# Splitting the normalised input in SBUF and transposing its halves by DMA, in a fused attention and FFN kernel

## The chip, the cores and the metric

The kernel runs on one core of one Trainium2 chip. The metric is the device time of one execution in microseconds (us), the median of several runs. Before the change it is 137.29 us (three runs, 137.19 to 137.31).

## The reference

The input x has 4 batches of 1024 tokens with 128 channels, in f32. With `xn = layernorm(x)` over the channels, the result is `x + attention(xn) + ffn(xn)`.

```python
Wm_attn = W_attn + (lora_attn_A @ lora_attn_B).reshape(W_attn.shape)
xa = einsum('btc,dc->btd', xn, Wm_attn)
xa = (xa - mean) * rsqrt(var + EPS) * bn_gamma + bn_beta   # mean, var over all 4096 tokens
q, k, v = split(xa, 3); att = softmax(causal(q k^T / sqrt(128)))
y = (att v) W_proj^T, then times (W_proj + lora_proj)^T
h = gelu(einsum('btd,hd->bth', xn, ternary(W_fc)))         # 512 hidden units
out_ffn = layernorm(h) * ln_w + ln_b, times ternary(W_proj)^T
```

## The kernel before

The 4096 tokens are 32 tiles of 128, tokens on partitions. Four tiles are a group g (8 groups). Every product of f32 data is made from f16 halves: a value is a high half (its f16 rounding) plus a low half (the rest), and three f16 matmuls replace one of f32.

Each engine has its own program, and semaphores set the order between them.

*Opening.* VectorE (DVE) takes the statistics of each x tile (L607, L610), GpSimd (POOL) raises them to the power of -0.5 (L324). ScalarE (ACT, L433) and POOL (L333) write the normalised tiles into `xn_ring`, which has four slots of one group each. For each group, TensorE (PE) transposes the four f32 tiles of 128x128 into a PSUM bank (L832, banks 5 and 6 in turn) and then adds their Gram product into bank 7 (L835). ACT copies the transposed bank to `xT_hi` in f16 (`x_hi`, L438), and DVE subtracts that from the bank to make `xT_lo` (`x_low`, L584). The group is then ready for use on PE as weights or as moving data.

*FFN.* `ffn_up` (L864, L865) multiplies two tiles by the ternary weights; it waits for `xlo_done` of the group. ACT applies gelu (L447) and writes the high half (L455), DVE takes the statistics (L634), POOL subtracts to make the low half (`split_low`, L354, 128x1024 elements). The SyncE queue (SP) transposes both halves by DMA (L279) from `e_split` into `eT`, in the order k = 0, 1, 2, ..., high half then low half. PE multiplies them by the second weights (L932 and L940 for the first two pairs, then `ffn_down`, L915 to L920).

*Weights.* From the Gram product and the weights the batch statistics of the attention are formed: POOL does a chain of small operations (L390 to L399, with `split_low(4)` ahead of them), and ACT (L502), PE (L956) and DVE (L702 to L725) go on from there.

*Attention.* 19 units of up to 1024 scores: PE makes scores (L996 to L999), DVE row maxima (L751), ACT two exponentials (L533, high half in f16 and the whole in f32), POOL the low half (L354), SP the transposes, PE the product with the values (L1020 to L1029). `STREAM` is the written order in which PE, ACT and DVE go through the FFN pairs, the queries and values (`qu`) and the units (`att`).

The names and lines that matter below: `x_hi` (L436), `x_low` (L582), `ln_products` on PE (L825), `ln_block` on DVE (L600: the x_low of an earlier group stands between the statistics and L614), `ln_norm` on POOL (L319) and on ACT (L427), `transposed` on SP (L275), `high_weight_products` (L923, it waits for `w_hi` of L497, which waits for `w_centred` of L682).

On DVE the order is x_low(0), ln_block(4) with x_low(1) in it, the weight threshold and ternary weights (L591 to L598), x_low(2), ln_block(5) with x_low(3) in it, the second ternary weights, x_low(4), statistics of pair 0, L622 to L626, x_low(5), statistics of pair 1, x_low(6), statistics of pair 2, x_low(7), L682, and statistics of pair 3. On POOL the order from the last block on is L324, L326, four L333, split_low(0), w_ln (L385), split_low(1), (2), (3), w_lo (L378), L361 to L363, split_low(4), L390 to L399.

Of the kernel before, what the change touches and what calls it, by code (L numbers as in the profile page):

```python
# [6 lines left out]
F32, F16, BF16, I32 = mybir.dt.float32, mybir.dt.float16, mybir.dt.bfloat16, mybir.dt.int32  # L7
ALU = mybir.AluOpType
ACT = mybir.ActivationFunctionType
AXX = mybir.AxisListType.X  # L10

P = 128
BATCH, T, C, R, H = 4, 1024, 128, 64, 512
TOKENS = BATCH * T
NT = TOKENS // P
GT = 4
NG = NT // GT
# [37 lines left out]
LN_BLOCK_OF = [next(i for i, (a, b) in enumerate(LN_BLOCKS) if a <= GT * g < b) for g in range(NG)]  # L55
ACT_TILES = [3, 3, 3, 3, 3, 2, 2, 2]
XN_SLOTS = 4
XT_BANKS = [5, 6]
UP_BANKS = 4
PREP_BANK = 5  # L60
STREAM = ([("ffn", k) for k in range(5, 12)]
# [16 lines left out]
def block_kernel(nc, x_d, w_d, lora_d, out_d):  # L78
    x_v = x_d.rearrange("b (n p) c -> p (b n) c", p=P)
    out_v = out_d.rearrange("b (n p) c -> p (b n) c", p=P)  # L80
    with ExitStack() as ctx:
        def sb(name, shape, dt=F32):
            return ctx.enter_context(nc.sbuf_tensor(name, shape, dt))

        def sem(name):
            return ctx.enter_context(nc.semaphore(name))
# [5 lines left out]
        ident = sb("ident", [P, P])  # L92
# [3 lines left out]
        ones = sb("ones", [P, P])  # L96
        neg_half = sb("neg_half", [P, 2 * GT])
        xn_ring = sb("xn_ring", [P, XN_SLOTS, GT, C + 1])
        xT_hi = sb("xT_hi", [P, TOKENS], F16)
        xT_lo = sb("xT_lo", [P, TOKENS], F16)  # L100
        ln_st = sb("ln_st", [P, NT, 6])
# [56 lines left out]
        banks = ctx.enter_context(nc.psum_tensor("banks", [P, 8, 512], F32))  # L158
# [12 lines left out]
        wq_fc_done, wq_pf_done = sem("wq_fc_done"), sem("wq_pf_done")  # L171
        ln_nmean_done = sem("ln_nmean_done")
        ln_arg_done, ln_nb_done = sem("ln_arg_done"), sem("ln_nb_done")
        xn_act, xn_pool, xT_done, xhi_done, xlo_done, gram_done = (
            sem("xn_act"), sem("xn_pool"), sem("xT_done"), sem("xhi_done"), sem("xlo_done"), sem("gram_done"))
        prep_mm, prep_wm, two_mm, two_done = sem("prep_mm"), sem("prep_wm"), sem("two_mm"), sem("two_done")
        wm_done, pf32_done = sem("wm_done"), sem("pf32_done")
        lnw_spread, lnw_all, lnw_done = sem("lnw_spread"), sem("lnw_all"), sem("lnw_done")
# [21 lines left out]
        def wait(eng, semaphore, value):  # L200

            if not isinstance(value, int) or value > 0:
                eng.wait_ge(semaphore, value)
# [19 lines left out]
        def tokens(n, k=1):  # L223
            return bass.ds(n * P, k * P)
# [18 lines left out]
        def landed(k):  # L243

            return 16 * (k // ET_BUFS + 1)
# [21 lines left out]
        @block.sync  # L267
        def _(sp):
            for k, (first, end) in enumerate(LN_BLOCKS):
                if k == 4:  # L270
                    sp.dma_start(w_sb[:, W_FC:W_PF], w_d[:, W_FC:W_PF]).then_inc(wfc_in, 16)
                sp.dma_start(x_sb[:, first:end, :], x_v[:, first:end, :]).then_inc(x_in[k], 16)
            sp.dma_start(w_sb[:, W_PF:], w_d[:, W_PF:]).then_inc(w_in, 16)

            def transposed(k, part, ready, arrived):  # L275

                wait(sp, used_done, k + 1 - ET_BUFS)
                sp.wait_ge(ready, k + 1)
                sp.dma_start(eT[:, k % ET_BUFS, part, 0:width(k) // P, :], e_split[:, k % E_BUFS, part, 0:width(k)],  # L279
                             transpose=True).then_inc(arrived[k % ET_BUFS], 16)  # L280

            def store(k):

                sp.wait_ge(fin_done, TILES_BEFORE[k + 1])
                for first, count in STORES[k]:
                    sp.dma_start(out_v[:, first:first + count, :], x_sb[:, first:first + count, :]).then_inc(out_done, 16)

            end = NF + BY_DMA
            for k in range(end):
                if k < end - 2:  # L290
                    transposed(k, 0, ehi_done, eT_hi_in)
                if k >= end - 3 and k + 1 < end:
                    transposed(k + 1, 0, ehi_done, eT_hi_in)
                transposed(k, 1, elo_done, eT_lo_in)
                if k - NF - AHEAD in STORES and k < end - 3:
                    store(k - NF - AHEAD)
            for at in sorted(STORES):
                if at + AHEAD >= BY_DMA - 3:
                    store(at)
            sp.wait_ge(out_done, 16 * sum(len(stores) for stores in list(STORES.values()) + list(ACT_STORES.values())))  # L300
# [3 lines left out]
        def _(pool):  # L304
# [14 lines left out]
            def ln_norm(k):  # L319

                first, end = LN_BLOCKS[k]
                block_tiles = slice(first, end)
                pool.wait_ge(ln_arg_done, k + 1)
                seq.link(nc.gpsimd.tensor_tensor(ln_r[:, block_tiles], ln_arg[:, block_tiles], neg_half[:, 0:end - first], ALU.pow))  # L324
                pool.wait_ge(ln_nmean_done, k + 1)
                nc.gpsimd.tensor_tensor(ln_nb[:, block_tiles], ln_nmean[:, block_tiles], ln_r[:, block_tiles],  # L326
                                        ALU.mult).then_inc(ln_nb_done, 1)
                pool.wait_ge(ln_nb_done, k + 1)
                for g in range(first // GT, end // GT):
                    wait(pool, gram_done, g + 1 - XN_SLOTS)  # L330
                    for t in range(ACT_TILES[g], GT):
                        n = GT * g + t
                        nc.gpsimd.tensor_scalar(xn_ring[:, g % XN_SLOTS, t, 0:C], x_sb[:, n, :], ln_r[:, n:n + 1],  # L333
                                                ln_nb[:, n:n + 1], ALU.mult, ALU.add).then_inc(xn_pool, 1)
# [79 lines left out]
        def _(act):  # L414
# [12 lines left out]
            def ln_norm(g):  # L427

                act.wait_ge(ln_nb_done, LN_BLOCK_OF[g] + 1)
                wait(act, gram_done, g + 1 - XN_SLOTS)  # L430
                for t in range(ACT_TILES[g]):
                    n = GT * g + t
                    nc.scalar.activation(xn_ring[:, g % XN_SLOTS, t, 0:C], x_sb[:, n, :], ACT.Identity,  # L433
                                         bias=ln_nb[:, n:n + 1], scale=ln_r[:, n:n + 1]).then_inc(xn_act, 1)

            def x_hi(g):  # L436
                act.wait_ge(xT_done, g + 1)
                nc.scalar.activation(xT_hi[:, tokens(GT * g, GT)], banks[:, XT_BANKS[g % 2], :], ACT.Copy).then_inc(xhi_done, 1)  # L438

            def gelu(n):  # L440

# [138 lines left out]
        def _(dve):  # L580
            seq = Sequence(dve, dve_seq)
            def x_low(g):  # L582
                dve.wait_ge(xhi_done, g + 1)
                nc.vector.tensor_tensor(xT_lo[:, tokens(GT * g, GT)], banks[:, XT_BANKS[g % 2], :],  # L584
                                        xT_hi[:, tokens(GT * g, GT)], ALU.subtract).then_inc(xlo_done, 1)

            def threshold(k):

# [233 lines left out]
        def _(pe):  # L822
            mm = nc.tensor.matmul

            def ln_products(g):  # L825

                slot = g % XN_SLOTS
                pe.wait_ge(xn_act, sum(ACT_TILES[:g + 1]))
                pe.wait_ge(xn_pool, GT * (g + 1) - sum(ACT_TILES[:g + 1]))
                wait(pe, xlo_done, g - 1)  # L830
                for t in range(GT):
                    last = nc.tensor.transpose(banks[:, XT_BANKS[g % 2], tokens(t)], xn_ring[:, slot, t, 0:C], ident[:])  # L832
                last.then_inc(xT_done, 1)
                for t in range(GT):
                    last = mm(banks[:, 7, 0:C + 1], xn_ring[:, slot, t, 0:C], xn_ring[:, slot, t, :],  # L835
                              start=(g == 0 and t == 0), stop=(g == NG - 1 and t == GT - 1))
                last.then_inc(gram_done, 1)
# [15 lines left out]
            def ffn_up(*tiles):  # L853

                for n in tiles:
                    if n // 2 >= 12:
                        slot_free("ffn", n // 2)
                    else:
                        wait(pe, gelu_done, n - 1 if n < 10 else n + 1 - UP_BANKS)
                    if n % 2 == 0:  # L860
                        pe.wait_ge(xlo_done, n // GT + 1)
                    if n == 10:
                        pe.wait_ge(wcentred_done, 1)
                    mm(banks[:, up_bank(n), :], xT_hi[:, tokens(n)], wq_fc[:], start=True, stop=False)  # L864
                    mm(banks[:, up_bank(n), :], xT_lo[:, tokens(n)], wq_fc[:], start=False, stop=True).then_inc(h_done, 1)  # L865
# [56 lines left out]

            def high_weight_products(m):  # L923

                pe.wait_ge(xlo_done, NG)
                pe.wait_ge(gram_cp, 1)
                pe.wait_ge(whi_done, 1)
                for part, arrived in ((0, eT_hi_in), (1, eT_lo_in)):
                    pe.wait_ge(arrived[m], landed(m))
                    for t in range(2):  # L930
                        for c in range(HC):
                            mm(banks[:, back_bank(m), C * t:C * (t + 1)], eT[:, m, part, HC * t + c, :], w_hi[:, c, :],  # L932
                               start=part + t + c == 0, stop=False, skip_group_check=True)
# [173 lines left out]
```

## Time and profile before

| what | before |
|---|---|
| median of 3 runs | 137.29 us |
| the profiled execution | 137.76 us |
| its span | 135.8 us |
| PE busy | 123.1 us (91%) |
| ACT busy | 111.0 us (82%) |
| POOL busy | 110.3 us (81%) |
| DVE busy | 107.9 us (79%) |

The profile is of one execution. Busy time is the time in which an engine had an instruction in work; matmuls are pipelined, so a busy PE is not PE at its peak. PEld is the weight load of PE, SPq the queue in which SP issues DMAs. The granted clock (PEclk) is the share of the full 2.4 GHz that TensorE was given.

### The profile page before, as it was taken

How to read it: one execution, taken by the hardware profiler on the slowest of the kernel's cores; microseconds unless marked ns; L12 is line 12 of the kernel's file. 1: busy time of each engine (PE TensorE's matmuls, PEld its weight loads, DVE VectorE, ACT ScalarE, POOL GpSimd, SP SyncE). 2: the span in 40 equal slices, each digit the busy share in tenths (PEclk: the TensorE clock that was granted, in tenths of full speed). 3: DMA queues.
4: the chain of work that ended last, by engine and by line, in shares of the span. 5: the costliest groups of instructions: out<-in, count | busy, mean ns of one | idle time of the engine just before them, and what ended most of it. 6: DMA issues, size and time to landing. Idle time of an engine off the chain costs nothing.

```text
span 135.8 us, 3847 instructions
## 1 busy us (share of the span) xinstructions
PE 123.1 (91%) x1377; PEld 99.2 (73%) x1377; DVE 107.9 (79%) x368; ACT 111.0 (82%) x182; POOL 110.3 (81%) x106
## 2 busy tenths in 40 slices
PE   5959988899795899999999999999999999996980
PEld 5959766678485677777687877877788778885970
DVE  0699999999694779998995994995995987892652
ACT  4079899989987789999959989999989899999300
POOL 4287649999989999999999969887898859999400
PEclk9986999999999999999999999999999999999999
DMA  4999004199985799999999999899999999999825
GB/s 123 235 309 323 0 0 77 32 172 195 140 145 103 148 128 232 190 127 242 179 151 196 194 108 231 154 126 223 183 124 229 231 134 228 195 145 196 235 82 154
DMA packets 76402, 22.47 MB, mean 165 GB/s; under 512 B 67872, under 2 KB 76064, under 8 KB 76384
## 3 DMA queue, kind: packets, MB, share of 16 engines
q1 hardware_dynamic: 75488, 21.64, 89.3%
q10 hardware_dynamic: 896, 0.59, 1.6%
q8 instruction: 11, 0.18, 0.5%
q14 instruction: 7, 0.06, 0.1%
HBM read 3.35 MB, written 2.10 MB: 40 GB/s over the span
## 4 chain that ended last, share of the span: by engine, by line
PE 53%; POOL 19%; DVE 11%; issue 7%; ACT 5%; DMA 3%; DVEq 0%; POOLq 0%; ACTq 0%
POOL e_split L354 10%; PE banks L915 4%; PE banks L916 4%; PE banks L920 4%; PE banks L997 4%; PE banks L996 4%; PE banks L998 4%; PE banks L1020 3%; PE banks L1029 3%; PE banks L1021 3%; PE banks L835 3%; DMA x_sb<-x_dram 3%; PE banks L865 2%; PE banks L864 2%; POOL x_sb L369 2%
## 5 line engine op out<-in xcount | busy, mean ns | idle before, releaser
L354 POOL TENSOR_TENSOR e_split<-e,e_split 128x1024 f16<-128x1024 f32 (+1 forms) x35 | 72.2, 2076 | 6.8 <-ACT e L533 6.5
L751 DVE TENSOR_REDUCE nmax<-banks 128x1 f32<-128x1024 f32 (+7 forms) x32 | 22.9, 750 | 7.9 <-PE banks L999 7.9
L533 ACT ACTIVATE e_split<-banks,nbias,amax 128x1024 f16<-128x1024 f32 (+7 forms) x32 | 25.4, 842 | 4.6 <-DVE nbias L755 4.4
L533 ACT ACTIVATE e<-banks,nbias,amax 128x1024 f32<-128x1024 f32 (+7 forms) x32 | 25.5, 850 | 0.0
L634 DVE BATCH_NORM_STATS2 fst<-e 128x6 f32<-128x512 f32 x32 | 20.4, 680 | 1.8 <-ACT e L447 1.8
L1020 PE MATMUL banks<-u_hi,eT 128*128 128x129 f16 x144 | 19.6, 220 | 0.3 <-DVE x_sb L770 0.3
L1021 PE MATMUL banks<-u_lo,eT 128*128 128x128 f16 x144 | 19.6, 219 | 0.0
L447 ACT ACTIVATE e<-banks 128x512 f32<-128x512 f32 x32 | 17.3, 596 | 0.7 <-PE banks L865 0.7
L455 ACT ACTIVATE e_split<-e 128x1024 f16<-128x1024 f32 x16 | 17.0, 1061 | 0.4
L915 PE MATMUL banks<-w_hi,eT 128*128 128x128 f16 x112 | 15.5, 219 | 1.0 <-DVE x_sb L646 1.0
L997 PE MATMUL banks<-xT_lo,qT_hi 128*128 128x512 f16 (+3 forms) x48 | 15.6, 326 | 0.0
L996 PE MATMUL banks<-xT_hi,qT_hi 128*128 128x512 f16 (+3 forms) x48 | 15.6, 325 | 0.0
L916 PE MATMUL banks<-w_lo,eT 128*128 128x128 f16 x112 | 15.5, 219 | 0.0
L998 PE MATMUL banks<-xT_hi,qT_lo 128*128 128x512 f16 (+3 forms) x48 | 15.4, 326 | 0.0
L1020 PEld LDWEIGHTS banks<-u_hi,eT 128*128 128x128 f16 x144 | 14.0, 98 | 1.3 <-DVE x_sb L770 0.5
L1021 PEld LDWEIGHTS banks<-u_lo,eT 128*128 128x128 f16 x144 | 14.1, 98 | 0.0
L433 ACT ACTIVATE xn_ring<-x_sb,ln_nb,ln_r 128x128 f32<-128x128 f32 x21 | 9.0, 490 | 5.6 <-POOL ln_nb L326 5.5
L1029 PE MATMUL banks<-u_hi,eT 128*128 128x129 f16 x144 | 13.4, 220 | 0.0
L915 PEld LDWEIGHTS banks<-w_hi,eT 128*128 128x128 f16 x112 | 10.9, 98 | 3.0 <-DVE x_sb L646 2.0
L324 POOL TENSOR_TENSOR ln_r<-ln_arg,neg_half 128x4 f32<-128x4 f32 (+1 forms) x6 | 7.3, 1221 | 6.8 <-DVE ln_arg L614 5.4
L864 PE MATMUL banks<-wq_fc,xT_hi 128*128 128x512 f16 x32 | 12.2, 380 | 0.4 <-ACT e L447 0.3
L865 PE MATMUL banks<-wq_fc,xT_lo 128*128 128x512 f16 x32 | 12.1, 379 | 0.0
(164 smaller groups left out, 308.5 us busy)
## 6 DMA issues: line engine op xcount, KB each, us to landing
x_sb<-x_dram SPq DMA_DIRECT2D x4, 256.0 KB, 5.0
x_sb<-x_dram SPq DMA_DIRECT2D x2, 512.0 KB, 7.3
eT<-e_split SPq DMA_TRANSPOSE x64, 3.4
out_dram<-x_sb SPq DMA_DIRECT2D x4, 256.0 KB, 2.7
w_sb<-w_dram SPq DMA_DIRECT2D x1, 775.0 KB, 8.1
out_dram<-x_sb SPq DMA_DIRECT2D x1, 512.0 KB, 3.5
w_sb<-w_dram SPq DMA_DIRECT2D x1, 256.0 KB, 5.6
lora_sb<-lora_dram ACTq DMA_DIRECT2D x1, 192.0 KB, 4.6
```

The costliest lines, as they stand in the source:

```text
L354: nc.gpsimd.tensor_tensor(e_split[:, buf, 1, 0:width(k)], e32[:, buf, 0:width(k)], e_split[:, buf, 0, 0:width(k)], ALU.subtract).then_inc( ...
L533: last = nc.scalar.activation(to[:, P * first:P * (first + i + 1)], scores_of(a, first, i + 1), ACT.Exp, bias=nbias[:, a % S_BUFS, s:s + 1 ...
L634: nc.vector.bn_stats(fst[:, n, :], e32[:, m % E_BUFS, H * t:H * (t + 1)]).then_inc(fst_done, 1)
L751: seq.mark(nc.vector.tensor_reduce(nmax[:, k % S_BUFS, s:s + 1], scores_of(k, first, i + 1), axis=AXX, op=ALU.max, negate=True))
L915: mm(to, eT[:, buf, 0, HC * t + c, :], w_hi[:, c, :], start=(c == 0), stop=False)
L916: mm(to, eT[:, buf, 0, HC * t + c, :], w_lo[:, c, :], start=False, stop=False)
L996: mm(to, qT_hi[:, query], xT_hi[:, keys], start=opens, stop=False, skip_group_check=True)
L997: mm(to, qT_hi[:, query], xT_lo[:, keys], start=False, stop=False, skip_group_check=True)
L998: mm(to, qT_lo[:, query], xT_hi[:, keys], start=False, stop=hi < end, skip_group_check=True)
L1020: mm(to, eT[:, buf, 0, first + j, :], u_hi[:, n, 0:SUM_COL], start=(j == 0), stop=False)
L1021: mm(to[:, 0:C], eT[:, buf, 0, first + j, :], u_lo[:, n, :], start=False, stop=False)
L1029: last = mm(to, eT[:, buf, 1, first + j, :], u_hi[:, n, 0:SUM_COL], start=False, stop=(j == i))
```

## The change

`x_hi` no longer reads a PSUM bank. It reads the f32 tiles of the group in `xn_ring` and writes their f16 rounding to a new buffer in SBUF, `x_split`, of four groups with a high and a low part each. `x_low` subtracts that from `xn_ring`: all its operands are in SBUF. SP then transposes each part of each group by DMA, 128x512 elements in f16, into `xT_hi` and `xT_lo`. The four PE transposes of each group are gone, the Gram product stays. The first five groups' DMAs stand ahead of the first `eT` transpose in SP's order, those of groups 5, 6 and 7 between the transposes of pairs 0, 1 and 5. `ffn_up` waits for the DMAs in place of `xlo_done`. ACT and POOL wait for `x_low` of the slot's earlier group before they write a slot of `xn_ring`, and `x_hi` and `x_low` wait for the DMAs of the earlier group before they write a part of `x_split`.

```diff
+        x_split = sb("x_split", [P, X_BUFS, 2, GT, C], F16)          # X_BUFS = 4
 # SP, behind the loads
+            def x_transposed(g, part):
+                sp.wait_ge((xhi_done, xlo_done)[part], g + 1)
+                sp.dma_start((xT_hi, xT_lo)[part][:, tokens(GT * g, GT)].rearrange("p (t c) -> p t c", t=GT),
+                             x_split[:, g % X_BUFS, part, :, :].rearrange("p t c -> p (t c)"), transpose=True).then_inc(xT_in[g], 16)
+            for g in range(5):
+                x_transposed(g, 0)
+                x_transposed(g, 1)
 # SP, between transposed(k, 0, ...) and transposed(k, 1, ...)
+                if k == 0:
+                    x_transposed(5, 0)
+                elif k == 1:
+                    x_transposed(6, 0)
+                    x_transposed(6, 1)
+                elif k == 5:
+                    x_transposed(7, 0)
+                    x_transposed(7, 1)
                 transposed(k, 1, elo_done, eT_lo_in)
+                if k == 0:
+                    x_transposed(5, 1)
 # POOL and ACT, in ln_norm
                     wait(pool, gram_done, g + 1 - XN_SLOTS)
+                    wait(pool, xlo_done, g + 1 - XN_SLOTS)
 # ACT
             def x_hi(g):
-                act.wait_ge(xT_done, g + 1)
-                nc.scalar.activation(xT_hi[:, tokens(GT * g, GT)], banks[:, XT_BANKS[g % 2], :], ACT.Copy).then_inc(xhi_done, 1)
+                act.wait_ge(xn_act, sum(ACT_TILES[:g + 1]))
+                act.wait_ge(xn_pool, GT * (g + 1) - sum(ACT_TILES[:g + 1]))
+                if g >= X_BUFS:
+                    act.wait_ge(xT_in[g - X_BUFS], 32)
+                nc.scalar.activation(x_split[:, g % X_BUFS, 0, :, :], xn_ring[:, g % XN_SLOTS, :, 0:C], ACT.Copy).then_inc(xhi_done, 1)
 # DVE
             def x_low(g):
                 dve.wait_ge(xhi_done, g + 1)
-                nc.vector.tensor_tensor(xT_lo[:, tokens(GT * g, GT)], banks[:, XT_BANKS[g % 2], :],
-                                        xT_hi[:, tokens(GT * g, GT)], ALU.subtract).then_inc(xlo_done, 1)
+                if g >= X_BUFS:
+                    dve.wait_ge(xT_in[g - X_BUFS], 32)
+                nc.vector.tensor_tensor(x_split[:, g % X_BUFS, 1, :, :], xn_ring[:, g % XN_SLOTS, :, 0:C],
+                                        x_split[:, g % X_BUFS, 0, :, :], ALU.subtract).then_inc(xlo_done, 1)
 # PE
-                wait(pe, xlo_done, g - 1)
-                for t in range(GT):
-                    last = nc.tensor.transpose(banks[:, XT_BANKS[g % 2], tokens(t)], xn_ring[:, slot, t, 0:C], ident[:])
-                last.then_inc(xT_done, 1)
 # PE, ffn_up
-                        pe.wait_ge(xlo_done, n // GT + 1)
+                        pe.wait_ge(xT_in[n // GT], 32)
```

## Rows read from the trace of the kernel before

**Rows 1.** Chain that ended last, 15 to 48 us: start, us, what.
```profile
21.67 1.73 POOL xn_ring L333 x4
...
28.19 0.60 ACT xT_hi L438
...
41.54 0.15 POOL bn L399
```

**Rows 2.** Windows: length, busy us of PE, PEld, DVE, ACT, POOL, clock, DMA share, GB/s.
```profile
8.50:10.20 1.70, 1.67 (x10) 1.67 (x11) 1.63 (x12) 1.17 (x4) 1.51 (x4) 0.64 1.20 290
...
13.60:17.00 3.40, 3.25 (x26) 2.67 (x25) 3.25 (x12) 2.82 (x8) 2.28 (x4) 1.00 0.00 0
...
47.60:60.00 12.40, 12.40 (x154) 9.35 (x152) 11.41 (x35) 11.85 (x23) 12.12 (x13) 1.00 1.17 172
```

**Rows 3.** Timeline of POOL, 13.6 to 31 us: start, duration, instruction, [idle before].
```profile
14.54 1.64 POOL L324 TENSOR_TENSOR ln_r<-ln_arg,neg_half 128x8 f32<-128x8 f32 x1 [1.39 <-DVE ln_nmean L616]
...
19.65 1.64 POOL L324 TENSOR_TENSOR ln_r<-ln_arg,neg_half 128x8 f32<-128x8 f32 x1 [1.78 <-DVE ln_arg L614]
...
23.37 2.14 POOL L354 TENSOR_TENSOR e_split<-e,e_split 128x1024 f16<-128x1024 f32 x1
25.47 1.04 POOL L385 TENSOR_TENSOR w_ln<-wq_pf,lnw_s 128x512 f32<-128x512 f16 x1
26.46 4.23 POOL L354 TENSOR_TENSOR e_split<-e,e_split 128x1024 f16<-128x1024 f32 x2
30.95 2.13 POOL L354 TENSOR_TENSOR e_split<-e,e_split 128x1024 f16<-128x1024 f32 x1 [0.26 <-ACT e_split L455]
```

**Rows 4.** Timeline of DVE, 13.6 to 36 us.
```profile
15.32 0.75 DVE L598 SCALAR_TENSOR_TENSOR wq_fc<-w_sb,thr,below 128x512 f16<-128x512 f32 x1
...
22.05 0.68 DVE L584 TENSOR_TENSOR xT_lo<-banks,xT_hi 128x512 f16<-128x512 f32 x1
...
25.23 0.68 DVE L584 TENSOR_TENSOR xT_lo<-banks,xT_hi 128x512 f16<-128x512 f32 x1
...
27.23 0.66 DVE L584 TENSOR_TENSOR xT_lo<-banks,xT_hi 128x512 f16<-128x512 f32 x1
...
29.21 0.66 DVE L584 TENSOR_TENSOR xT_lo<-banks,xT_hi 128x512 f16<-128x512 f32 x1
```

**Rows 5.** Timeline of ACT, 16 to 42.5 us.
```profile
28.19 0.60 ACT L438 ACTIVATE xT_hi<-banks 128x512 f16<-128x512 f32 x1 [0.41 <-PE banks L832]
...
41.72 0.40 ACT L502 ACTIVATE wq_scaled<-wm,bn 128x128 f32<-128x128 f32 x1 [1.57 <-POOL bn L399]
```

**Rows 6.** A POOL and a DVE instruction side by side; all of L616 (ns min/median/max).
```profile
7.29 0.44 POOL L333 TENSOR_SCALAR xn_ring<-x_sb,ln_r,ln_nb 128x128 f32<-128x128 f32 x1
...
7.47 0.28 DVE L616 TENSOR_SCALAR ln_nmean<-ln_mv 128x4 f32<-128x4 f32 x1
...
L616 DVE TENSOR_SCALAR ln_nmean<-ln_mv x6: 161/162/283, 5.7 to 19.5; 128x4 f32<-128x4 f32 x4, 128x8 f32<-128x8 f32 x2
```

**Rows 7.** Timeline of PE: first use of xT, first and third FFN product.
```profile
16.13 0.39 PE L864 MATMUL banks<-wq_fc,xT_hi 128*128 128x512 f16 x1 [0.15 <-DVE wq_fc L598]
...
31.79 1.95 PE L932 MATMUL banks<-w_hi,eT 128*128 128x128 f16 x32
...
37.38 0.23 PE L915 MATMUL banks<-w_hi,eT 128*128 128x128 f16 x1 [1.01 <-DVE x_sb L646]
```

**Rows 8.** Groups by line and form (busy, mean ns); one line's matmuls (ns min/median/max).
```profile
L584 DVE TENSOR_TENSOR xT_lo<-banks,xT_hi 128x512 f16<-128x512 f32 x8 | 5.4, 671 | 0.1
...
L497 ACT ACTIVATE w_hi<-w_centred 128x512 f16<-128x512 f32 x1 | 0.6, 629 | 0.0
...
L832 PE MATMUL banks<-ident,xn_ring x32: 272/273/421, 8.5 to 27.9; 128*128 128x128 f32 x32
```

**Rows 9.** DMA transposes: median us to landing; issue time on SP (ns min/median/max).
```profile
eT<-e_split SPq DMA_TRANSPOSE x64, 3.4
...
L279 SPq DMA_TRANSPOSE eT<-e_split x64: 1231/1284/2277, 20.9 to 123.1; - x64
```

More of the change, by code:

```diff
@@ L57 @@
 XN_SLOTS = 4
-XT_BANKS = [5, 6]
+X_BUFS = 4
 UP_BANKS = 4
@@ L173, in block_kernel @@
         ln_arg_done, ln_nb_done = sem("ln_arg_done"), sem("ln_nb_done")
-        xn_act, xn_pool, xT_done, xhi_done, xlo_done, gram_done = (
-            sem("xn_act"), sem("xn_pool"), sem("xT_done"), sem("xhi_done"), sem("xlo_done"), sem("gram_done"))
+        xn_act, xn_pool, xhi_done, xlo_done, gram_done = (
+            sem("xn_act"), sem("xn_pool"), sem("xhi_done"), sem("xlo_done"), sem("gram_done"))
+        xT_in = [sem(f"xT_in{g}") for g in range(NG)]
         prep_mm, prep_wm, two_mm, two_done = sem("prep_mm"), sem("prep_wm"), sem("two_mm"), sem("two_done")
@@ L430, in ln_norm @@
                 wait(act, gram_done, g + 1 - XN_SLOTS)
+                wait(act, xlo_done, g + 1 - XN_SLOTS)
                 for t in range(ACT_TILES[g]):
@@ L923, in high_weight_products @@
             def high_weight_products(m):
-                pe.wait_ge(xlo_done, NG)
                 pe.wait_ge(gram_cp, 1)
```

## The prediction, made before the changed kernel ran

> **What bounds the kernel now.** I read the chain of waits first, then the timelines of each engine where the chain crosses the edited code, then the windows and the DMA view. From 47 us on the chain is PE work, and PE has no gap: it is busy 12.40 of 12.40 us in the first window there, and the windows 60 to 80 and 80 to 104 look the same [rows 2]. What counts for an edit in the opening is therefore when this stretch of PE can begin. Before it the chain is mostly POOL's: from the four normalisations at 21.67 through the low halves and w_ln to the last small operation at 41.54 [rows 1], which ACT waits 1.57 us for [rows 5]. POOL runs through that stretch with one wait, 0.26 us before the fourth low half, on ACT's high half [rows 3]; and that one goes back to ACT's 0.41 us wait for the PE transposes of group 7 [rows 5], where the chain leaves POOL for a moment [rows 1]. So in the opening POOL is the engine whose microseconds count one for one. PE's are worth little there: it waited 1.01 us as late as 37.38 [rows 7].
>
> **The change part by part.** The sum is made against the profiled execution (span 135.8, time 137.76, so 1.96 lies outside the span); it stands 0.47 above the median of 137.29, and I add the difference to the median.
>
> *PE transposes gone.* 32 of them, 273 ns each but overlapped [rows 8]. They lie in PE's slack, but for one place: ACT's 0.41 us wait [rows 5]. Without it ACT reaches the fourth high half earlier, and POOL's 0.26 us go: -0.26. It can't give more there, as POOL itself is the next that is late.
>
> *x_hi from SBUF.* Same elements, same engine. The nearest SBUF row, w_hi of 128x512, took 629 ns; the PSUM form took 0.60 us at 28.19 [rows 5, 8]. Some 0.04 us times four (groups 4 to 7) is 0.16 later on ACT, which leaves 0.25 of the 0.41. That still covers POOL's 0.26 within 0.01.
>
> *x_low from SBUF, alone.* 671 ns from PSUM [rows 8]. The nearest DVE row with both inputs in SBUF is L598, 0.75 us with a scalar pointer as well [rows 4]. By itself the new form takes between 0.60 and 0.75; I take 0.67. DVE paces POOL up to 19.65 (its waits of 1.39 and 1.78 [rows 3] are for DVE), so four of them stand on the path: between -0.3 and +0.3, taken as 0.
>
> *x_low from SBUF, beside POOL.* This decides the case. Before, x_low had one input in SBUF; now it has two, and it runs where POOL streams from SBUF: group 4's at 22.05 falls among POOL's four normalisations (21.67 to 23.40), group 5's at 25.23 at the end of the first low half (23.37 to 25.51), group 6's at 27.23 inside the second (from 26.46), group 7's at 29.21 inside the third (to 30.69) [rows 1, 3, 4]. Is there a price? Two rows speak. A small DVE operation at 7.47, SBUF to SBUF, took 283 ns where its median is 162, and it ended at 7.75, when the POOL normalisation beside it (7.29 to 7.73) ended [rows 6]. Against that, L598 at 15.32 ran beside the power function of POOL (14.54 to 16.18) in 0.75 us, without a stretch that long [rows 3, 4]; but that POOL operation reads eight elements per partition and then computes, while the low halves stream 1024. I weigh the first row more, as it is the one beside streaming. So the bounds are 0 and, at each of the four places, one whole x_low on POOL, which can't start its next instruction while DVE has the way: 0.6 us each (starts of x_low and of what follows it on DVE lie about 0.6 apart), 2.4 in all. I take the upper end: +2.4.
>
> The Trainium skill, "SBUF — State Buffer", section "Who interferes with whom", has the rule: a DVE instruction with two SBUF inputs contends with a GpSimd instruction that reads SBUF, and whoever comes first holds the shared pair for its whole instruction. By it the sum would be the +2.4 above; by the row at 15.32 alone it would be 0. The row contradicts the rule's "whole instruction" for the power function, and the row at 7.47 agrees with it.
>
> DVE waits too, longest for group 6 (to the end of the second low half) and for group 7, about 3 us altogether by 30 us. What is late behind it: w_centred, w_hi, and PE's first FFN product, which starts near 34.5 in place of 31.79 [rows 7]. PE gives back 1.01 at 37.38 [rows 7], so it is some 1.8 late, and POOL at 2.1 stays the later one. Groups 0 and 2 also meet POOL, but POOL waits 1.39 and 1.78 us afterwards [rows 3], which hides 0.6 each.
>
> *Sixteen DMAs.* Half as wide as an eT transpose, which costs SP 1.28 us to issue and lands in 3.4 [rows 9]; so 0.64 to 1.28 each, taken as 0.64. Group 0: x_hi and x_low end near 10.9 and 11.5; the DMA share is 0.00 from 13.6 on [rows 2], so the loads ahead are done by then, and both land by 13.6 plus 1 to 2.5; the first use is at 16.13 [rows 7]: hidden. Later groups are used 4 us or more after they are made. Queued behind the x transposes on SP are the eT transposes of pairs 0 and 1: from x_low(4) at 22.7, five x issues and three eT issues stand before the low half of pair 1, 22.7 + 5 x 0.64 + 3 x 1.28 = 29.7, landed 33.1, and PE needs it in the last quarter of the product at 31.79, at 33.3. So 0; with 1.28 for each, 3.2 later, of which PE's waits (1.01 here, and one of like size at POOL's last small operation) take about 2.4: at most +0.8. The transposes of group 7, behind pair 4 on SP, go out near 41, and are used after 55.
>
> *New waits.* ACT and POOL wait for x_low four groups back, and x_hi and x_low for DMAs four groups back: all past by 3 us or more. PE's ffn_up waits are treated above. 0.
>
> Sum: +2.4 - 0.26 = +2.1: span 137.9, the profiled execution 139.9, the median **139.4**.
>
> **The rivals.**
> 1. *No contention (the other side).* L598 beside the power function is the rule, and DVE and POOL don't meet. Then what is left is -0.26, plus up to 0.3 either way for x_low's own length on the path up to 19.65: 137.0, between 136.7 and 137.3. It decides from the point at which x_low(5) to (7) keep about 0.67 us beside L354. For it: L598's row [rows 4]. Against: the row at 7.47 [rows 6], and that no DVE instruction of any length with two SBUF inputs lies beside a low half, so that nothing in this trace shows them meeting unharmed.
> 2. *Shared, not exclusive.* Both slow down while they overlap, by half of the 0.6 each: +1.2 - 0.26, 138.2. For it: the 283 ns row is short, and can't tell a stretch from a block.
> 3. *The SP queue.* The x transposes push the eT transposes back by their upper bound: +0.8 - 0.26 without contention, 137.8. Against it: an x transpose moves half as much as the 1.28 us row, so the upper bound asks that issue time not depend on size.
> 4. *The clock.* TensorE was granted 0.64 between 8.5 and 10.2 us [rows 2], after it had stood idle; with less work in the opening it could fall again, to 1.2 GHz, and each PE piece between 17 and 28 us doubles. Some 1 us of these is on the path: +0.8, 138.1. Against it: PE was busy 3.25 of 3.40 us from 13.6 on, at a clock of 1.00 [rows 2], and the transposes are only some 0.65 us of work for each group.
>
> **How the numbers follow.** Full contention 0.52, shared 0.10, no contention 0.29, SP queue 0.05, clock 0.04. The likeliest one's own range is 138.7 to 140.1 (three to four of the four places cost the full 0.6, and up to 0.5 for DVE's lateness). No contention reaches down to 136.7; leaving out its lower third and a tenth above, the range of 8 in 10 is 136.9 to 140.2. A measurement of this kernel can tell about 0.2% from no change, 0.27 us. No contention falls about two thirds below 137.02 and one third inside the band, and a little of the others does: faster 0.19, same 0.12, slower 0.69.
>
> **What would show it.** Right: x_low(5), (6), (7) last well over 0.67 us in the trace, ending just after an L354 ends, and POOL has gaps of about 0.6 us (or L354 instructions that much longer) at four places between 21.7 and 33; POOL's last small operation is at 43.7 in place of 41.54; PE then runs as before. Each step by itself: ACT's 0.41 us wait is gone; ffn_up at 16.13 has no DMA wait; the x transposes take 0.6 to 0.7 us to issue; the clock stays at 1.00 from 13.6 on. Wrong: L354 and x_low side by side at their old durations, and L399 at 41.3.

## The result, and the profile after

The changed kernel takes 143.0 us (median of 4 runs, 141.0 to 144.0), against 137.3 before. The ratio is 1.030, with a 95% interval of 1.027 to 1.034: slower, by about twice what was forecast (139.4), and outside the range (136.9 to 140.2). Some executions of any kernel fall into a slower state: the medians here are of all runs, and the ratios, here and below, leave those runs out, so this one goes with the two lower times, 141.0 and 142.2. The profiled execution took 141.02 us, with a span of 139.2: 3.4 us more than before.

Section 1 of the page after (busy us, share of the span, instructions):

```profile
PE 119.8 (86%) x1345; PEld 95.5 (69%) x1345; DVE 110.4 (79%) x368; ACT 111.1 (80%) x182; POOL 113.0 (81%) x106
```

PE lost 3.3 us of work and POOL shows 2.7 us more, though it computes the same. The timeline of DVE after has the four x_low (groups 4 to 7) that were shown of before [rows 4], as L614, and w_centred, which follows the last of them:

```profile
21.71 0.68 DVE L614 TENSOR_TENSOR x_split<-xn_ring,x_split 128x512 f16<-128x512 f32 x1
...
24.89 1.34 DVE L614 TENSOR_TENSOR x_split<-xn_ring,x_split 128x512 f16<-128x512 f32 x1
...
27.56 2.21 DVE L614 TENSOR_TENSOR x_split<-xn_ring,x_split 128x512 f16<-128x512 f32 x1
...
31.10 1.21 DVE L614 TENSOR_TENSOR x_split<-xn_ring,x_split 128x512 f16<-128x512 f32 x1
32.23 0.68 DVE L712 SCALAR_TENSOR_TENSOR w_centred<-banks,w_ln 128x512 f32<-128x512 f32 x1
```

Group 5's took 1.34 us, group 6's 2.21 and group 7's 1.21, where the same subtraction took 0.66 to 0.68. POOL, over the same stretch (its rows before are [rows 1, 3]):

```profile
21.34 2.25 POOL L356 TENSOR_SCALAR xn_ring<-x_sb,ln_r,ln_nb 128x128 f32<-128x128 f32 x4
23.55 2.13 POOL L377 TENSOR_TENSOR e_split<-e,e_split 128x1024 f16<-128x1024 f32 x1
25.64 1.49 POOL L408 TENSOR_TENSOR w_ln<-wq_pf,lnw_s 128x512 f32<-128x512 f16 x1
27.09 7.22 POOL L377 TENSOR_TENSOR e_split<-e,e_split 128x1024 f16<-128x1024 f32 x3
...
42.72 0.19 POOL L422 TENSOR_TENSOR bn<-bn 128x1 f32<-128x1 f32 x1
```

The four normalisations grew from 1.73 to 2.25, w_ln from 1.04 to 1.49, and the three low halves that follow take 7.22 where three of 2.13 are 6.4. POOL's last small operation starts at 42.72, against 41.54 in the chain before [rows 1]: 1.2 us late.

The timeline of SP, with the issues of the x transposes (L280) and of the eT transposes (L291):

```profile
10.61 1.29 SPq L280 DMA_TRANSPOSE xT_hi<-x_split  x1
11.95 1.25 SPq L280 DMA_TRANSPOSE xT_lo<-x_split  x1
...
22.41 1.26 SPq L280 DMA_TRANSPOSE xT_lo<-x_split  x1
23.72 2.20 SPq L291 DMA_TRANSPOSE eT<-e_split  x1
...
33.95 11.27 SPq L291 DMA_TRANSPOSE eT<-e_split  x8
45.26 1.27 SPq L280 DMA_TRANSPOSE xT_hi<-x_split  x1
46.57 1.26 SPq L280 DMA_TRANSPOSE xT_lo<-x_split  x1
47.88 57.94 SPq L291 DMA_TRANSPOSE eT<-e_split  x39
```

An x transpose moves half of what an eT transpose does, and takes SP about the same 1.26 us to issue. From 10.61 to 47.88 SP issued 27 transposes, one every 1.38 us, and each record starts within 0.05 us of the end of the one before. In the kernel before, the first eT transpose goes out at 20.93, not at 23.72, and the first fifty are 1.63 us apart, so that SP has time to spare:

```profile
20.93 81.52 SPq L279 DMA_TRANSPOSE eT<-e_split  x50
```

What PE waits for in the changed kernel, from its timeline:

```profile
33.05 0.38 PE L890 MATMUL banks<-wq_fc,xT_hi 128*128 128x512 f16 x1 [2.29 <-DVE w_centred L712]
...
37.27 0.62 PE L957 MATMUL banks<-w_hi,eT 128*128 128x128 f16 x8 [1.85 <-DMA eT<-e_split]
...
47.34 0.70 PE L993 MATMUL banks<-m_diag,ones 128*128 128x256 f32 x2 [0.36 <-DVE m_diag L736]
...
51.21 0.40 PE L946 MATMUL banks<-w_hi,eT 128*128 128x128 f16 x4 [0.52 <-DMA eT<-e_split]
...
54.86 0.40 PE L946 MATMUL banks<-w_hi,eT 128*128 128x128 f16 x4 [1.27 <-DMA eT<-e_split]
```

The first of these waits is for w_centred, which DVE begins at 32.23, behind the three lengthened x_low. L957 is the line of L932 before, and it waits for the low half of pair 1; the waits at 51.21 and 54.86 are for the low halves of pairs 5 and 6. The chain of waits after 47 us is no longer PE alone:

```profile
49.39 1.16 SPq L291
50.66 4.16 DMA eT<-e_split
54.86 0.40 PE banks L946 x4
```

Two marks of progress split the loss. The product of the maxima (L993, L968 before) starts at 47.34, and before it started at 46.03:

```profile
46.03 0.70 PE L968 MATMUL banks<-m_diag,ones 128*128 128x256 f32 x2 [0.43 <-DVE m_diag L706]
```

That is 1.3 us late. A row maximum of the third attention unit, from the timeline of DVE before:

```profile
74.91 0.96 DVE L751 TENSOR_REDUCE nmax<-banks 128x1 f32<-128x768 f32 x1 [1.59 <-PE banks L999]
```

The same reduction in the changed kernel:

```profile
78.23 0.96 DVE L781 TENSOR_REDUCE nmax<-banks 128x1 f32<-128x768 f32 x1 [1.83 <-PE banks L1024]
```

3.3 us late, and it stays so to the end. Between the two lie the waits for eT at 51.21 and 54.86, and ACT's for a buffer that a late eT transpose still reads, the longest of them this one:

```profile
57.45 1.06 ACT L483 ACTIVATE e_split<-e 128x1024 f16<-128x1024 f32 x1 [2.86 <-DMA eT<-e_split]
```

That left two candidates, 1.3 us that end before 47 and 2.0 between 47 and 58, and the experiments take them apart.

### The profile page after: what moved, and what is told of

Read it like the earlier page. It is cut to its first block, busy times and chain, and to the rows that moved or that the text cites. A ratio compares the mean times of both kernels' runs of the same rounds, so it can differ in the third digit from the quotient of the medians.

```text
span 139.2 us, 3811 instructions
## 1 busy us (share of the span) xinstructions
PE 119.8 (86%) x1345; PEld 95.5 (69%) x1345; DVE 110.4 (79%) x368; ACT 111.1 (80%) x182; POOL 113.0 (81%) x106
## 4 chain that ended last, share of the span: by engine, by line
PE 55%; POOL 15%; DVE 10%; DMA 9%; issue 6%; ACT 2%; SPq 1%; DVEq 0%; POOLq 0%
DMA eT<-e_split 6%; POOL e_split L377 6%; PE banks L1054 6%; PE banks L1021 5%; PE banks L1023 5%; PE banks L1022 5%; PE banks L1045 5%; PE banks L1046 5%; PE banks L946 4%; PE banks L941 3%; PE banks L942 3%; DVE ln_st L637 3%; DMA x_sb<-x_dram 2%; POOL xn_ring L356 2%; POOL ln_r L346 2%
## 5 line engine op out<-in xcount | busy, mean ns | idle before, releaser
L377 POOL TENSOR_TENSOR e_split<-e,e_split 128x1024 f16<-128x1024 f32 (+1 forms) x35 | 73.2, 2103 | 8.4 <-ACT e L561 6.6
L941 PE MATMUL banks<-w_hi,eT 128*128 128x128 f16 x112 | 15.5, 219 | 0.0
L861 PE MATMUL banks<-xn_ring 128*128 128x129 f32 x64 | 10.3, 315 | 4.1 <-ACT xn_ring L457 3.3
L861 PEld LDWEIGHTS banks<-xn_ring 128*128 128x128 f32 x64 | 9.1, 220 | 5.2 <-ACT xn_ring L457 5.2
L946 PE MATMUL banks<-w_hi,eT 128*128 128x128 f16 x112 | 10.8, 219 | 1.8 <-DMA eT<-e_split 1.8
```

The source lines that it names most:

```text
L377: nc.gpsimd.tensor_tensor(e_split[:, buf, 1, 0:width(k)], e32[:, buf, 0:width(k)], e_split[:, buf, 0, 0:width(k)], ALU.subtract).then_inc( ...
L941: mm(to, eT[:, buf, 0, HC * t + c, :], w_hi[:, c, :], start=(c == 0), stop=False)
```

## The experiments

Theory A: DVE's x_low with two inputs in SBUF and POOL's instructions block each other. Theory B: each added transpose costs SP a fixed 1.26 us, and the eT transposes come too late. Rivals: one of them is everything; it is bytes and not issues; it is the place in the order; it is the clock. The times of each are given as the ratio to the kernel before, run on the same chip.

**Part A alone.**

```diff
-                nc.vector.tensor_tensor(xT_lo[:, tokens(GT * g, GT)], banks[:, XT_BANKS[g % 2], :],
-                                        xT_hi[:, tokens(GT * g, GT)], ALU.subtract)
+                nc.vector.tensor_tensor(xT_lo[:, ...], xn_ring[:, g % XN_SLOTS, :, 0:C], xT_hi[:, ...], ALU.subtract)
 # and wait(..., xlo_done, g + 1 - XN_SLOTS) in ln_norm of ACT and POOL
```

> The kernel before, with one part of the change alone: x_low takes both inputs from SBUF (xn_ring and xT_hi, so that the low half is a wrong number), and ACT and POOL wait for it before they reuse a slot. PE transposes stay, no added DMAs. Theory A (DVE and POOL block each other where both read SBUF): x_low(5), (6), (7) last 1.2 to 2.2 us in place of 0.67, POOL's last small operation L399 is at 42.9 in place of 41.5, and the time is 1.0 to 1.5 us above before (138.3 to 138.8). Rival (the whole loss is the SP queue): no change, 137.1 to 137.5. The sum as predicted (four whole x_low on POOL): 139.4.

Measured: 139.2 us, ratio 1.0125 (1.008 to 1.017), about 1.7 us. The x_low of groups 5, 6 and 7 and the three low halves last as long as in the changed kernel, to the hundredth:

```profile
25.00 1.34 DVE L586 TENSOR_TENSOR xT_lo<-xn_ring,xT_hi 128x512 f16<-128x512 f32 x1
27.67 2.21 DVE L586 TENSOR_TENSOR xT_lo<-xn_ring,xT_hi 128x512 f16<-128x512 f32 x1
31.21 1.21 DVE L586 TENSOR_TENSOR xT_lo<-xn_ring,xT_hi 128x512 f16<-128x512 f32 x1
```

```profile
27.20 7.22 POOL L355 TENSOR_TENSOR e_split<-e,e_split 128x1024 f16<-128x1024 f32 x3
...
42.83 0.19 POOL L400 TENSOR_TENSOR bn<-bn 128x1 f32<-128x1 f32 x1
```

So the contention is real, needs nothing else of the change, and costs 1.7 us by itself; it is not the whole loss. The transposes are still on PE here, and ACT waits for those of group 7:

```profile
28.92 0.60 ACT L440 ACTIVATE xT_hi<-banks 128x512 f16<-128x512 f32 x1 [1.09 <-PE banks L834]
```

Yet POOL's wait of 0.26 us in the kernel before [rows 3] is gone: POOL is late enough by itself.

**Part B alone.**

```diff
+            def x_transposed(g, part):
+                sp.wait_ge((xhi_done, xlo_done)[part], g + 1)
+                sp.dma_start(spare[:, g, part, 0:4, :], (xT_hi, xT_lo)[part][:, tokens(GT * g, 4)], transpose=True)...
 # called at the places of the changed kernel; nobody reads spare
```

> The kernel before, with another part alone: 16 more DMA transposes of 128x512 at the places in SP's order where the changed kernel has them, with the same waits, into a buffer that nobody reads. Theory B (each takes SP 1.26 us to issue however small, and pushes the eT transposes back until PE and ACT wait for them): 1.5 to 2.5 us above before (138.8 to 139.8), with PE waits for DMA of eT in front of L920 or L932. Rival (the queue's slack hides them, the loss is all contention): 137.1 to 137.5.

Measured: 142.1 us, ratio 1.033 (1.030 to 1.037). That is the loss of the whole change, from DMAs that nobody waits for. PE waits 1.28 and 3.27 us for the eT of pair 1, in the product at L955 (L932 before):

```profile
33.78 0.61 PE L955 MATMUL banks<-w_hi,eT 128*128 128x128 f16 x8 [1.28 <-DMA eT<-e_split]
37.66 1.03 PE L955 MATMUL banks<-w_hi,eT 128*128 128x128 f16 x8 [3.27 <-DMA eT<-e_split]
```

The expectation was too low by 2 us: I had taken B for what was left over after A, and the two don't add. (The two waits are those of the profiled run, 143.2 us, the longest of the four.)

**Issues or bytes.** The same 16 DMAs, each of 128x128.

```diff
-                sp.dma_start(spare[:, g, part, 0:4, :], (xT_hi, xT_lo)[part][:, tokens(GT * g, 4)], transpose=True)...
+                sp.dma_start(spare[:, g, part, 0:1, :], (xT_hi, xT_lo)[part][:, tokens(GT * g, 1)], transpose=True)...
```

> The kernel before with the same 16 added DMA transposes at the same places, but each of 128x128, a quarter of the bytes. Fixed issue time: SP still shows 1.25 us or more for each, PE waits for the DMA of eT in front of L932 as with the wide ones (4.6 us), and the time is near the 142.1 of the wide ones (141 or more). Rival (bytes, or issue time by size): 0.3 us each, no PE wait, 137.1 to 137.8.

Measured: 141.5 us, ratio 1.031 (1.029 to 1.033). The issue times on SP (ns min/median/max) of the quarter-size transposes, and then of the wide ones of the run before:

```profile
L280 SPq DMA_TRANSPOSE spare<-xT_hi x8: 1182/1232/1535, 10.4 to 44.6; - x8
```

```profile
L280 SPq DMA_TRANSPOSE spare<-xT_hi x8: 1264/1273/1424, 10.6 to 45.5; - x8
```

1.23 us for 128x128, 1.27 for 128x512, and 1.28 for 128x1024 [rows 9]. A quarter of the bytes gives back 0.2% of the 3.3%. It is the number of issues, not the bytes.

**Half the issues, same bytes.**

```diff
-        x_split = sb("x_split", [P, X_BUFS, 2, GT, C], F16)
+        x_split = sb("x_split", [P, X_BUFS, GT, 2, C], F16)      # and xT = sb("xT", [P, NT, 2, P], F16)
+                sp.wait_ge(xlo_done, g + 1)
+                sp.dma_start(xT[:, bass.ds(GT * g, GT), :, :].rearrange("p t h c -> p (t h) c"),
+                             x_split[:, g % X_BUFS, :, :, :].rearrange("p t h c -> p (t h c)"), transpose=True)...
```

> The changed kernel with one DMA for each group in place of two: x_split and xT are laid out with the high and the low part of a tile side by side, and one transpose of 128x1024 moves both. Same bytes, 8 issues fewer. Theory B with a fixed issue time (1.26 to 1.3 us each): SP has 10 us less to do, the DMA waits of PE and ACT mostly go, and 1.2 to 2.2 us of the 3.7 come back (138.8 to 139.8); what stays is the contention. Rival (the bytes or the DMA engines are the price, or issue time goes by size): no gain, 140.7 or more.

Measured: 139.6 us, ratio 1.016 (1.012 to 1.020). Half of the loss is back from merging two DMAs into one, with the contention still there (its ratio alone was 1.0125). In this trace PE waits for no eT before 125 us and ACT once before 60, 0.75 us, and PE's product of the maxima starts where it does in the kernel with part A alone (47.36):

```profile
47.42 0.70 PE L995 MATMUL banks<-m_diag,ones 128*128 128x256 f32 x2 [0.43 <-DVE m_diag L738]
```

**The change without the contention.**

```diff
-                nc.vector.tensor_tensor(x_split[:, g % X_BUFS, 1, :, :], xn_ring[:, g % XN_SLOTS, :, 0:C],
+                nc.vector.tensor_tensor(x_split[:, g % X_BUFS, 1, :, :], banks[:, XT_BANKS[g % 2], :].rearrange(...),
                                         x_split[:, g % X_BUFS, 0, :, :], ALU.subtract)
```

> The changed kernel without the contention: x_low takes one input from a PSUM bank (its content is not xn, so the low half is a wrong number) and the other from x_split. DMAs and the rest as in the changed kernel. Theory A and B side by side, additive: 1.0 to 1.5 below the changed kernel (139.5 to 140.2). If the SP queue alone sets the end (the two overlap, the later one counts): within 0.5 of the changed kernel. If contention is all: 137.0 to 137.4.

Measured: 144.1 us, ratio 1.041 (1.036 to 1.045). A miss: not a microsecond came back. POOL's last small operation is early again, at 40.95, and PE gains nothing from it, because it stands in front of the eT of pair 1 (first POOL, then PE):

```profile
40.95 0.19 POOL L424 TENSOR_TENSOR bn<-bn 128x1 f32<-128x1 f32 x1
...
38.21 1.03 PE L963 MATMUL banks<-w_hi,eT 128*128 128x128 f16 x8 [3.88 <-DMA eT<-e_split]
```

So with 16 added issues the queue comes last and hides the contention. Why this kernel is even 1% slower than the changed one isn't settled. In its profile the transfer that PE waited for landed 3.8 us after its issue against 3.3, and the granted clock fell to 0.50 after that wait, where the changed kernel kept 1.00:

```profile
38.00:40.00 2.00, 1.79 (x11) 1.24 (x12) 0.00 (x0) 0.00 (x0) 1.67 (x6) 0.50 1.07 212
```

One profile of each doesn't show that this is the rule. (The columns are those of [rows 2].)

**Both reduced.** One DMA for each group, and x_low with one input from PSUM.

> One DMA of 128x1024 for each group, and x_low with one input from PSUM (wrong content, so a wrong low half): both suspected costs reduced. If the contention is the 2.2 us that the one-DMA kernel still had over before: 137.0 to 137.7. If eight more issues on SP are still too many: DMA waits of PE remain in front of the first FFN products and the time is 138.3 or more.

Measured: 138.1 us, ratio 1.006 (1.0035 to 1.008), between the two expectations. Of the 1.6% that the one-DMA kernel lost, 1.0% was the contention, and 0.6% is left, with one wait of PE for eT before 60 us:

```profile
33.93 0.62 PE L965 MATMUL banks<-w_hi,eT 128*128 128x128 f16 x8 [1.34 <-DMA eT<-e_split]
```

The seven ratios make one table:

| added transposes | x_low with one input in SBUF | with two |
|---|---|---|
| 0 | 1 (before) | 1.0125 |
| 8, of 128x1024 | 1.006 | 1.016 |
| 16, of 128x512 | 1.033 and 1.041 | 1.030 (the change) |

With few issues the contention shows in full (1.25%, 1.0%), with 16 it doesn't show at all: the later one counts. The first row and the 1.033 are kernels that still have their transposes on PE, which is worth nothing that can be measured (below).

**The place in SP's order.** The DMAs of groups 5, 6 and 7 behind the high halves of pairs 4, 6 and 8.

```diff
+                if k in (4, 6, 8):
+                    x_transposed(3 + k // 2, 0)
+                    x_transposed(3 + k // 2, 1)
```

> The changed kernel with the same 16 DMAs, but those of groups 5, 6 and 7 stand on SP behind the high halves of pairs 4, 6 and 8, where the FFN still doesn't need them. If the place in SP's order is the fault: the eT of pairs 0 and 1 goes out 5 us earlier, PE's 1.9 us wait in front of L957 goes, and the time falls by 1.5 to 2.5 (138.7 to 139.7), to the contention. If the sum of issue times on SP is the fault (busy without a gap from 10.6 to 50): the waits only move to pairs 4 to 8 and less than 1 us comes back (140.2 or more).

Measured: 145.0 us, ratio 1.051 (1.044 to 1.059). That lies inside the second expectation (140.2 or more), but neither of the two foresaw a time above that of the change: the wait within the first product is gone, and a longer one stands at pair 6, with one of 2.57 us on ACT.

```profile
34.50 2.66 PE L950 MATMUL banks<-w_hi,eT 128*128 128x128 f16 x32
...
55.03 0.40 PE L939 MATMUL banks<-w_hi,eT 128*128 128x128 f16 x4 [2.31 <-DMA eT<-e_split]
```

Near 50 us SP is behind in either order, and PE has no other idle time left there in which the debt could be paid. Part of the loss comes at the end, in a wait for an eT transpose of the attention:

```profile
128.98 0.64 PE L1047 MATMUL banks<-u_hi,eT 128*128 128x129 f16 x8 [2.70 <-DMA eT<-e_split]
```

The changed kernel waits 1.52 us there, and the kernel before 1.26 for POOL. Why the wait grew, the runs don't show.

**The transposes on PE alone.** Before, without them; nothing else.

> The kernel before without the PE transposes and nothing else: x_hi and x_low read the two PSUM banks, whose content is then not xn, so that all that follows has wrong numbers. What the change gains by itself. Theory: ACT's 0.41 us wait before group 7 goes, POOL's last small operation is 0.2 to 0.4 earlier, time 136.9 to 137.2. Rival (transposes are on no path): 137.3. Rival (less PE work lets the clock fall in the opening): above 137.6 with a granted clock under 1.00 after 14 us.

Measured: 137.9 us, ratio 1.002 (0.9995 to 1.005): no gain that can be measured. ACT's wait is gone and the first operation of the folded weights (L956) starts at 41.90 where it was 42.46, but the whole, at best, is where it was. The rival that less PE work lets the clock fall is out as well: it is at 1.00 from 10 us on in this profile.

**The clock.** In the kernel with the 16 added DMAs the granted clock fell to 0.50 after PE had waited. Windows of that kernel (length, busy us of PE, PEld, DVE, ACT, POOL, clock, DMA share, GB/s):

```profile
36.00:38.00 2.00, 0.34 (x4) 0.34 (x5) 0.00 (x0) 0.00 (x0) 2.00 (x2) 0.70 1.05 197
38.00:40.00 2.00, 2.00 (x11) 1.10 (x10) 0.00 (x0) 0.41 (x1) 1.75 (x5) 0.50 1.25 175
40.00:42.00 2.00, 2.00 (x18) 1.80 (x17) 0.70 (x3) 1.71 (x3) 1.69 (x7) 0.50 1.09 205
```

```diff
                 for part, arrived in ((0, eT_hi_in), (1, eT_lo_in)):
+                    for _ in range(((0, 0), (5, 14))[m][part]):
+                        mm(banks[:, PREP_BANK, :], xT_hi[:, tokens(0)], wq_fc[:], start=True, stop=True)
                     pe.wait_ge(arrived[m], landed(m))
```

> The kernel before with the 16 added DMAs of 128x512 (142.1 us, 3.3% over before), and PE is given matmuls that nobody needs in front of its two waits for the eT of pair 1: 5 of 128x512 for the wait of 1.28 us and 14 for that of 3.27 us. If the clock that is granted after those idle stretches (0.50 between 38 and 42 us) is part of the price: the granted clock stays at 1.00 from 34 to 44 us and 1.5 to 3 us come back (139.0 to 140.6). If the price is the late DMA alone: the time stays at 141.5 or more, whatever the clock.

Measured: 142.4 us, ratio 1.036 (1.028 to 1.043). The same stretch of this kernel, in the columns above:

```profile
38.00:40.00 2.00, 1.08 (x11) 0.76 (x12) 0.00 (x0) 0.00 (x0) 1.75 (x5) 1.00 1.00 190
```

And from the timeline of its PE:

```profile
53.99 0.40 PE L943 MATMUL banks<-w_hi,eT 128*128 128x128 f16 x4 [1.65 <-DMA eT<-e_split]
```

The clock held, the time didn't move. The product of the maxima started at 49.00 in place of 50.62; what the fast clock gave back there PE lost again at 53.99, waiting for eT. The halved clock after a stall is here a sign of the price, not the price.

**By DMA only where SP is free.** Groups 0 to 3 by DMA, groups 4 to 7 by PE as before.

```diff
+BY_X_DMA = 4
+            for g in range(BY_X_DMA):
+                x_transposed(g, 0)
+                x_transposed(g, 1)
 # x_hi, x_low, ln_products, ffn_up: the form of the change for g < BY_X_DMA, else the one before
```

> Groups 0 to 3 as in the changed kernel (x_split, DMA), groups 4 to 7 as before (PE transposes, x_low from PSUM). SP has nothing else to do before 21 us, and the x_low that meets POOL's low halves is gone. Theory (queue behind 21 us and contention beside the low halves are the whole loss): within 0.3 us of before, 137.0 to 137.6, no PE wait for DMA. Rival (some cost lies in the early groups too: the last x transpose is issued until 21 us and pushes the first eT back): 137.8 to 138.8.

Measured: 137.5 us, ratio 1.002 (1.000 to 1.004). Eight x transposes of 128x512 cost some 0.2%, at the edge of what can be told, where SP has nothing behind them: the first eT goes out at 21.04, where it was 20.93. No engine waits for eT before 60 us. The two x_low that meet POOL early (groups 0 and 2) fall into time in which POOL waits for DVE anyway.

**The order on PE.** On top of that, and on the kernel before, the products of group 7 ahead of the sums of w_ln.

```diff
+            ln_products(7)
             pe.wait_ge(wln_done, 1)
             for c in range(HC):
                 last = mm(banks[:, 2, 0:C], ones[:], w_ln[:, c, :], ...)
             last.then_inc(wsum_done, 1)
-            ln_products(7)
```

> As the kernel with groups 0 to 3 by DMA, and on PE the products of group 7 stand ahead of the sums of w_ln (L902), which wait for POOL. ACT's 0.41 us wait for the transposes of group 7 goes and POOL's 0.26 us with it: 0.2 to 0.3 below that kernel. If the sums, now later, hold up w_centred: no gain or up to 0.5 slower.

> The kernel before with that swap on PE alone: all transposes on PE. 0.2 to 0.3 below before (137.0 to 137.15), which would be all that removing the transposes gives, without a DMA. If w_centred is held up by the later sums: 137.3 or more.

Measured: 137.3 us, ratio 1.000 (0.998 to 1.001), and on the kernel before 137.0 us, ratio 0.998 (0.996 to 0.9996). ACT's wait ahead of xT_hi of group 7 is gone in both. The swap alone is the fastest kernel of this study, faster than before by 0.2%, which is just at what can be told, and it has every transpose on PE.

## Why the prediction was wrong

- *What bounds the kernel now.* Right: POOL sets when PE's stretch can begin, and it shifts the rest one for one. The kernel with part A alone shows it: POOL 1.3 us later at its last small operation (42.83 against 41.54), and the row maximum of the same unit 1.35 later (76.26 against 74.91).
- *PE transposes gone, -0.26.* The wait went as foretold; alone it gave nothing that can be measured (1.002, 0.9995 to 1.005), the swap 0.2%. In the sum the term stood on the wrong ground: with part A alone ACT still waits 1.09 us for PE's transposes, and POOL's gap is gone all the same. The term was small enough not to matter.
- *x_low from SBUF, alone.* Right: 0.66 to 0.69 us for groups 0 to 4, where nothing holds it up. Group 4's (21.71, 0.68 us) came first and POOL paid.
- *x_low beside POOL, +2.4.* The mechanism was right, in the places foretold, and the size too large: 1.7 us measured with part A alone. POOL paid about 0.5 us in the normalisations, 0.45 in w_ln and 0.45 in each of the last two low halves, some 1.9 in all where 2.4 stood in the sum: a place cost 0.45 to 0.5, less than a whole x_low. POOL's last small operation is only 1.2 late, because its wait of 0.26 fell away and the normalisations began 0.3 earlier (21.34 against 21.67), for a reason that the runs don't show. That the mechanism was right was in part luck: the row at 7.47, on which the prediction leaned, is a TENSOR_SCALAR with one tensor as input [rows 6], and no row of before had two inputs in SBUF beside a low half.
- *The rule of the Trainium skill, "SBUF — State Buffer", "Who interferes with whom".* It says that a DVE instruction with two inputs in SBUF contends with a GpSimd instruction that reads SBUF, and that the first to come holds the shared pair for its whole instruction. In the changed kernel the trace agrees with it: x_low of group 6, begun at 27.56 inside a low half, ended at 29.77, 0.55 us after that low half of 2.13 from 27.09 was over (29.22). L628 (L598 before) at 14.97 beside the power function (14.36 to 16.00) still took 0.75, so "whole instruction" doesn't hold for that one.
- *Sixteen DMAs, 0 and at most +0.8.* This is the step that failed, twice. I took the issue time by size, 0.64 us for half the bytes, with the row of 1.28 us for the full size before me and no second size to compare; it is 1.23 to 1.28 for all three sizes measured. And the upper bound, which had the right issue time, counted one use of eT (pair 1) and let PE's idle time pay for it. The debt isn't paid there: SP is behind from the first eT transpose (23.72 against 20.93) to 48 us, the transposes of each later pair go out 3.5 to 5.4 us late, and ACT waits for its buffers. The two issues of group 7, priced at nothing because their own user comes after 55 us, go out at 45.26 and 46.57 ahead of the low half of pair 5, and PE waits for that and for pair 6. By itself this part costs 3.3%, about 4.6 us, against the 0.8 of the bound.
- *New waits.* Right for ffn_up's (PE waits for no xT in the trace).
- *The sum.* I added the terms. They are two queues that meet at PE, so the later one counts: 1.25% and 3.3% alone, 3.0% together.
- *The rivals.* No contention is refuted by the x_low rows, sharing by the 2.21 us row. The SP queue, to which I gave 0.05, was the main cause: it cost 4.6 us alone, where the rival had +0.8. The clock does fall to 0.50 for a stretch in some of these kernels, but in the profile of the changed kernel it stays at 1.00 from 12 us on, after the waits of 2.29 and 1.85 us too: it is not the cause there.

## What to carry to other kernels

Price a DMA transpose on its queue by the issue, not by the byte: count the issues that stand between the first one and the first user of the last, times the issue time of the row, and see whether the queue ever comes to rest. If two small transposes can be one, lay the data out for that. Before an elementwise operation gets a second SBUF input, look at what POOL does beside it; and when two costs feed the same waiting engine, take the later one, not their sum.

## What the runs showed of the hardware that I had not expected

- The issue of a DMA transpose on SP takes 1.23 us for 128x128, 1.27 for 128x512 and 1.28 for 128x1024 (f16, SBUF to SBUF); its landing takes 2.4, 2.5 and 3.4 to 3.5 us (medians).
- A blocked x_low waits for the end of the POOL instruction beside it: 2.21 us in place of 0.67 inside a low half of 2.13 us.
- In the kernel with 16 added DMAs, PE was granted 0.50, which is 1.2 GHz, from 38 to 42 us, after its waits of 1.28 and 3.27 us; keeping it busy held it at 1.00 and saved nothing here.
